# First phase of the experts ends with half 9 instead of half 11; the steps that follow attention are placed anew among the expert blocks

### What is the reference?

```python
x = x + _L0_conv_ref(_gn(x), ...)
t = _to_tokens(x)
t = t + _L1_attn_ref(_ln_t(t), ...)   # 8 heads, window of 65, layer norm, linear + relu, layer norm
t = t + _L1_ffn_ref(_ln_t(t), ...)
...
def _L1_ffn_ref(x, Wr, br, ln_g, ln_b, W1, b1, W2, b2):
    logits = xt @ Wr + br
    probs = jax.nn.softmax(logits, axis=-1)
    top_p, top_idx = jax.lax.top_k(probs, TOP_K)           # TOP_K = 2 of 8
    weights = top_p / top_p.sum(axis=-1, keepdims=True)
    xn = (xt - mu) * jax.lax.rsqrt(var + LN_EPS)
    xe = xn[None, :, :] * ln_g[:, None, :] + ln_b[:, None, :]
    h = jax.nn.gelu(jnp.einsum('end,edh->enh', xe, W1) + b1[:, None, :], approximate=False)
    y = jnp.einsum('enh,ehd->end', h, W2) + b2[:, None, :]
    ...
    out = (weights[:, :, None] * sel).sum(axis=1)
```

### What was edited?

The first phase now holds halves 0 to 9 (88 blocks), the second halves 10 to 15 (56 blocks); 144 blocks in all, as before. Halves are routed in eight groups of two; six groups (halves 0 to 11) are routed from the attention beats, of which the sixth takes its places and labels only among the expert blocks, where its rows are also stored. Half 12 is turned upright in the beats. The first table is made at beat 60 instead of 62. 80 blocks are unrolled on TensorE, ScalarE and VectorE, 88 on GpSimd. Among the blocks the steps have new numbers, reaching to block 65; `squares2`, `close`, `choose`, `mark`, `place` and `totals` are cut into parts, and VectorE does some parts ahead of a block's copies and some between the copies and the bias. GpSimd's tick before each store of a block goes in the unrolled blocks, and its sends take two of three blocks instead of one of two. The second pad stores follow the load of block 79 instead of block 87.

```diff
-SPLIT = 12
+SPLIT = 10
...
-    PARTS = [(h, h + 1) for h in range(0, 10, 2)] + [(10,), (11,), (12, 13), (14, 15)]
+    PARTS = [(h, h + 1) for h in range(0, NS, 2)]
     GRP = len(PARTS)
-    GA = GRP - 2
-    UNROLLED = 88
-    FOLD = {52: 0, 53: 1, 55: 2, 57: 3, 58: 4, 59: 5, 60: 6, 61: 7}
+    GA, GB = SPLIT // 2, 6
+    UNROLLED = 80
+    FOLD = {52: 0, 53: 1, 54: 2, 56: 3, 57: 4, 58: 5, 60: 6, 61: 7}
+    LISTED = 60
...
     def turn_beat(h):
-        return 7 + US * h + (8 if h < 10 else 7 if h == 10 else 5)
+        return 7 + US * h + (8 if h < 12 else 7)
...
# SyncE
-                with sp.Fori(1, UNROLLED // NBX) as i:
+                with sp.Fori(1, PBLOCKS[0] // NBX - 1) as i:
                     for j in range(NBX):
                         sp.wait_ge(gone[j], i * 16)
                         load(0, i * NBX + j, j)
                 pads(1)
...
# GpSimd
                 def pick(ph, b, j):
-                    pool.wait_ge(e_ticked, b)
-                    pool.wait_ge(weighted, b + 1)
-                    nc.gpsimd.tensor_tensor(e_tick[:, 1:2], e_tick[:, 0:1], e_tick[:, 0:1], ALU.add)\
-                      .then_inc(e_ticked, 1)
+                    if isinstance(b, int):
+                        pool.wait_ge(weighted, b + 1)
+                    else:
...
                 def between(s):
-                    if s == 8:
-                        root(GA)
-                    if s == 11:
-                        power_of(GA)
-                    if s == 20:
-                        root(GA + 1)
-                    if s == 23:
-                        power_of(GA + 1)
-                    if 20 <= s < 52 and s % 2 == 0:
-                        send_one(GA, (s - 20) // 2)
-                    if 52 <= s < 84 and s % 2 == 0:
-                        send_one(GA + 1, (s - 52) // 2)
+                    if s == 17:
+                        power_of(6)
+                    if s == 38:
+                        root(7)
+                    if s == 47:
+                        power_of(7)
+                    for g, start in ((5, 4), (6, 28), (7, 56)):
+                        if start <= s < start + 24 and (s - start) % 3 < 2:
+                            send_one(g, (s - start) // 3 * 2 + (s - start) % 3)
...
# TensorE, the steps among the blocks
-                        upright_tail(12)
+                        upright_tail(13)
...
-                    if s == 5:
-                        upright_tail(13)
-                    if s == 6:
+                    if s == 8:
                         pe.wait_ge(kept2, 15)
                         var2(14)
...
-                    if s == 9:
+                    if s == 15:
                         pe.wait_ge(inverted2, 2 * 14 + 1)
                         linear(15)
-                        upright_tail(14)
-                    if s == 12:
+                    if s == 18:
                         pe.wait_ge(clipped, 16)
                         centre2(15)
...
-                    if s == 17:
+                    if s == 28:
+                        upright_tail(14)
+                    if s == 34:
                         upright_tail(15)
-                    if s == 25:
-                        pe.wait_ge(route, routed(GA) + 9)
-                        counts(GA + 1, p_m)
-                    if s == 40:
-                        pe.wait_ge(route, routed(GA + 1) + 9)
+                    if s == 49:
+                        pe.wait_ge(route, routed(6) + 9)
+                        counts(7, p_m)
+                    if s == 64:
+                        pe.wait_ge(route, routed(7) + 9)
                         lists(1, p_m)
...
# VectorE
                 def step(s, j):
-                    for back, stage in ((0, copy_x), (0, copy_w), (2, add_bias)):
-                        if not isinstance(s, int) or 0 <= s - back < BLOCKS:
-                            stage(s - back, (j - back) % NBX)
-
-                def between(s):
+                    whole = not isinstance(s, int)
+                    if whole or s < BLOCKS:
+                        copy_x(s, j)
+                        copy_w(s, j)
+                    if not whole:
+                        behind(s)
+                    if whole or s >= 2:
+                        add_bias(s - 2, (j - 2) % NBX)
+
+                def ahead(s):
...
                 for s in range(UNROLLED):
-                    between(s)
+                    ahead(s)
                     step(s, s % NBX)
```

More of the change, by code:

```diff
@@ L1062, in turn_beat @@
     def turn_beat(h):
-        return 7 + US * h + (8 if h < 10 else 7 if h == 10 else 5)
+        return 7 + US * h + (8 if h < 12 else 7)
     def turned_at(t):
-        found = [h for h in range(SPLIT) if turn_beat(h) == t]
+        found = [h for h in range(13) if turn_beat(h) == t]
         return found[0] if found else None
@@ L1071, in beat_of @@
     def beat_of(g, what):
-        last = PARTS[g][-1]
-        steps = (0, 1, 2, 3, 4) if last < 10 else (0, 1, 2, 2, 3) if last == 10 else (1, 1, 2, 2, 3)
-        return turn_beat(last) + 2 + steps[what]
+        return turn_beat(PARTS[g][-1]) + 2 + what
     def group_at(t, what):
-        found = [g for g in range(GA) if beat_of(g, what) == t]
+        found = [g for g in range(GB) if beat_of(g, what) == t]
         return found[0] if found else None
-    def late(g):
-        return g in (GA - 2, GA - 1)
-    SHARES = [4 if len(PARTS[g]) > 1 else 2 if PARTS[g][-1] < 11 else 1 for g in range(GA)]
+    SHARES = [4] * GB
     def centred_at(t):
@@ L1355, in complete @@
                     for j in range(2):
-                        sp.wait_ge(sent[j], 16 * 2 * TPC * (NS if ph else SPLIT) // 2)
+                        sp.wait_ge(sent[j], 16 * 2 * TPC * len([h for h in range(NS if ph else SPLIT) if h // 2 % 2 == j]))
                 def load(ph, b, j):
@@ L1377, in _ @@
                 pads(1)
-                with sp.Fori(UNROLLED // NBX, PBLOCKS[0] // NBX) as i:
+                with sp.Fori(PBLOCKS[0] // NBX - 1, PBLOCKS[0] // NBX) as i:
                     for j in range(NBX):
@@ L1414, in rows @@
                     for k in range(a, a + tiles(g)):
[L1415 to L1420, removed]
+                        nc.gpsimd.tensor_scalar(pay[1][:, k, 0:P], pay[0][:, k, 0:P], inv[:, 1, k:k + 1],
+                                                nb[:, k:k + 1], ALU.mult, ALU.add).then_inc(paid, 1)
                         nc.gpsimd.tensor_scalar(pay[0][:, k, 0:P], pay[0][:, k, 0:P], inv[:, 1, k:k + 1],
@@ L1424, in paid_by @@
                 def paid_by(g):
-                    return sum(tiles(i) * (1 if late(i) else 2) for i in range(g + 1))
+                    return sum(2 * tiles(i) for i in range(g + 1))
                 def send(g, part):
@@ L1457, in send_one @@
                         pool.wait_ge(labelled, g * 2 + 2)
-                        pool.wait_ge(rowed, (g - GA + 1) * NT)
+                        pool.wait_ge(paid, paid_by(min(g, GB - 1)))
+                        if g >= GB:
+                            pool.wait_ge(rowed, (g - GB + 1) * NT)
                         nc.gpsimd.tensor_tensor(tick[:, 1:2], tick[:, 0:1], tick[:, 0:1], ALU.add)\
@@ L1522, in _ @@
                         send(g, 0)
-                for b in range(UNROLLED):
+                for b in range(PBLOCKS[0]):
                     between(b + 2)
                     pick(0, b, b % NBX)
-                with pool.Fori(UNROLLED // NBX, PBLOCKS[0] // NBX) as i:
-                    for j in range(NBX):
-                        pick(0, i * NBX + j, j)
                 with pool.Fori(PBLOCKS[0] // NBX, BLOCKS // NBX) as i:
@@ L1588, in emptied @@
                         pe.wait_ge(refolded, FOLD[t] + 1)
+                    if t == LISTED:
+                        pe.wait_ge(final, 2)
                 def scores(t):
@@ L1986, in layers, with log_spread, exp_spread @@
                         act.activation(nsq[:], p_s[:, 2], ACT.Ln, bias=eps[:]).then_inc(n_logged, 1)
+                def log_spread(g):
+                    act.wait_ge(noted, noted_by(g + 1))
+                    act.activation(inv[:, :, ring(g)], spread[:, :, ring(g)], ACT.Ln).then_inc(logged, 1)
+                def exp_spread(g):
+                    act.wait_ge(logged, g + 1)
+                    act.activation(inv[:, :, ring(g)], inv[:, :, ring(g)], ACT.Exp, scale=-0.5).then_inc(rooted, 1)
                 def roots(t):
@@ L2011, in roots @@
                         act.activation(ex[:, 0:n], dif[:, 0:n], ACT.Exp).then_inc(power, 1)
[L2012 to L2018, removed]
                 first_square(0)
@@ L2077, in between @@
                         copy_out(NU - 2)
-                    if s == 2:
+                    if s == 1:
                         copy_out(NU - 1)
                         clip(14)
+                    if s == 3:
+                        lift_tail(13)
                     if s == 4:
-                        lift_tail(12)
+                        squares2(14)
```

(206 more changed lines are left out.)

55 lines of the change are left out of this document (27 added, 28 removed).

### Where does the old version spend its time?

How to read it: one execution, slowest core, us unless ns; L and a number is a source line. 1 busy time by engine, 2 the same in 40 slices (tenths; PEclk the granted TensorE clock), 3 DMA queues, 4 the chain that set the end, 5 groups by cost and what they waited for, 6 DMA issues and landing times. The chain is left out here.

```text
span 1456.5 us, 41454 instructions
## 1 busy us (share of the span) xinstructions
PE 1187.2 (82%) x13530; PEld 800.8 (55%) x13531; DVE 987.3 (68%) x2345; ACT 766.0 (53%) x1992; POOL 728.1 (50%) x840
## 2 busy tenths in 40 slices
PE   3982599999999997999888888877666889979944
PEld 1542244444444444566555555565455889879943
DVE  4996889888888844667777777777345654434425
ACT  1221455545454524788676765654454566647730
POOL 3000387777878870112456555457134678735530
PEclk9996699999999998999998999986988899989975
DMA  3001000000000004111121121212111222222219
GB/s 127 0 0 44 4 0 1 0 0 0 0 0 0 0 8 131 43 44 30 29 75 40 41 56 41 60 44 84 60 29 34 61 73 84 82 61 66 68 60 318
DMA packets 69651, 69.09 MB, mean 47 GB/s; under 512 B 13791, under 2 KB 58719, under 8 KB 69111
## 3 DMA queue, kind: packets, MB, share of 16 engines
q1 hardware_dynamic: 58487, 44.70, 11.4%
q0 software_dynamic: 8704, 18.11, 3.7%
q10 hardware_dynamic: 2304, 4.20, 0.7%
HBM read 31.49 MB, written 24.61 MB: 39 GB/s over the span
## 5 line engine op out<-in xcount | busy, mean ns | idle before, releaser
L2064 ACT ACTIVATE XA<-a_ps,e_b 128x128 f32<-128x128 f32 x576 | 164.8, 369 | 143.5 <-PE a_ps L1697 142.9
L1907 ACT ACTIVATE a_E<-a_E,a_nm 128x96 f32<-128x96 f32 x512 | 148.7, 363 | 94.5 <-DVE a_nm L2175 94.5
L477 POOL TENSOR_TENSOR s_pc<-s_wide,VP 128x512 f32<-128x512 f32 x112 | 143.0, 1277 | 61.2 <-ACT s_wide L556 55.4
L1697 PE MATMUL a_ps<-XA 128*128 128x128 f32 x1152 | 161.0, 285 | 5.4 <-DVE XA L2396 5.3
L1707 PE MATMUL a_pt<-e_shared,XA 128*128 x1152 | 163.0, 286 | 2.0 <-ACT XA L2064 1.3
L710 PE MATMUL s_pbc<-s_AT,s_sel 120*128 120x512 bf16 x400 | 134.7, 387 | 32.9 <-ACT s_wide L556 17.5
L1471 POOL DMA_INDIRECT picks<-XA x144 | 143.0, 993 | 35.0 <-issue 25.0
L468 POOL TENSOR_TENSOR s_acc<-s_acc,s_pb 128x512 f32<-128x512 f32 x112 | 142.2, 1270 | 22.1 <-DVE s_pb L639 21.7
L1697 PEld LDWEIGHTS a_ps<-XA 128*128 128x128 f32 x1152 | 146.2, 199 | 10.9 <-issue 10.3
L721 PE MATMUL s_pout<-s_pa,s_opT 128*128 128x512 f32 x288 | 149.9, 601 | 0.0
L1707 PEld LDWEIGHTS a_pt<-e_shared,XA 128*128 128x128 f32 x1152 | 145.9, 199 | 4.7 <-issue 3.0
(11 more groups left out here) (299 smaller groups left out, 2451.1 us busy)
## 6 DMA issues: line engine op xcount, KB each, us to landing
a_V<-a_VT SPq DMA_DIRECT2D x176, 68.0 KB
XA<-slots SPq DMA_DIRECT2D x144, 66.0 KB, 1.8
c_y<-picks SPq DMA_DIRECT2D x16, 512.0 KB, 6.0
X<-in_x SPq DMA_DIRECT2D x8, 512.0 KB, 7.9
out<-c_o ACTq DMA_DIRECT2D x16, 256.0 KB
picks<-XA POOLq DMA_INDIRECT x144, 2.3
slots<-in_c_pad SPq DMA_DIRECT2D x32, 66.0 KB
e_w<-in_w SPq DMA_DIRECT2D x1, 2048.0 KB
```

The costliest lines, as they stand in the source:

```text
L477: nc.gpsimd.tensor_tensor(prod_c[k][:].rearrange("p (a b) -> p a b", a=HALF), wide[k][:].rearrange("p (a b) -> p a b", a=HALF), window(n, ...
L1697: last = pe.matmul(p_h[j % 2][:, q * P:(q + 1) * P], w1s[j % 2][:, q * P:(q + 1) * P], xT[j % 2], start=True, stop=True)
L1907: act.activation(E[t % 2][:, o, :], E[t % 2][:, o, :], ACT.Exp, bias=nm[:, t % 2, o:o + 1]).then_inc(powered, 1)
L2064: ins = act.activation(hT[j % 2][:, q * P:(q + 1) * P], p_h[j % 2][:, q * P:(q + 1) * P], ACT.Gelu, bias=ew.b1[:, bass.ds(e, 1), q:q + 1]. ...
```

### How fast was the old version?

| what | value |
|---|---|
| time, median of 3 runs (lowest to highest) | 1461.31 us (1450.32 to 1463.06) |
| time of the profiled execution | 1458.28 us |
| its span | 1456.5 us |
| TensorE busy | 1187.2 us (82%) |
| VectorE busy | 987.3 us (68%) |
| ScalarE busy | 766.0 us (53%) |
| GpSimd busy | 728.1 us (50%) |
| mean granted TensorE clock | 0.911 |

### Faster or slower?

Run time went down by 3.7%.

| what | before | after |
|---|---|---|
| time, median of 4 runs (lowest to highest) | 1458.62 us (1450.32 to 1463.06) | 1404.03 us (1402.9 to 1406.41) |
| ratio, 95% interval | | 0.9634 [0.9586, 0.9683] |
| span of the profiled execution | 1456.5 us | 1401.7 us |
| mean granted TensorE clock | 0.911 | 0.934 |

What follows compares the result with a forecast made beforehand. Attention beats were taken to set the time up to about 1025 us, then the expert blocks, slowed by waits between in-order queues. Gains of 31 + 4 + 5 = 40 us took 1461 to 1421 us, range 1393 to 1453.

Steps and rivals of the forecast that it cites:

- Half of 63 us back in the blocks, 31 us: Expert blocks from 1030 to 1180 us: 63 us above the later pace, of which half, 31 us, was counted back.
- Three means for it: Expert blocks: steps behind ready results, half 12's turning into attention beats, copies between routing pieces; together 31 us.
- 4 us at the switch from attention to the blocks, by earlier loads: At the switch: pad stores go out before attention ends, block loads start earlier, and 4.32 us of waiting go.
- 5 us in the last beats, 1 us a beat: Last attention beats, 10 us each: groups of single halves leave, estimated 1 us each over five, 5 us.
- GpSimd's tick off the path: GpSimd's row stores: one tick less per store is off the path, so no gain was counted.
- The second pad stores keep their stall: Load queue: second pad stores still stand ahead of eight loads, so the stall stays and no gain was counted.
- The strongest way to the other side: Expert blocks: mixing costs per block, 24 more at 1.5 us, 36 us, time 1488 us; chance of slower 0.07.

### Why the prediction came out in its range, and where its terms were off

The prediction gave 1421 us with a range of 1393 to 1453 us; the kernel takes 1404.03 us. The forecast was a gain of 40 us, the measured one is 54.6 us. The main cause of it is the placing of the last halves' layer norms and routing behind results that are already there. On the kernel before, with the split and the groups of halves kept, the new block numbers and the cut steps that go with them brought the first blocks (0 to 41) from 148.1 to 110.7 us and the kernel from 1453.71 to 1424.03 us (ratio 0.9792); in its profiled execution 6.3 us of this were gained in attention beats 0 to 56 and 12.8 us lost again in blocks 41 to 78. With the steps put back to about their old numbers in the kernel after, blocks 0 to 41 went from 109.7 to 126.0 us, and TensorE's wait for VectorE's copy of a block's input came back with 12.4 us. The second cause is VectorE's routing of halves 10 and 11, most of which left the last attention beats: with 10.8 us of small instructions, whose results nothing uses, put there on VectorE in the kernel after, beats 56 to 63 went back from 49.7 to 67.5 us and the kernel from 1404.03 to 1421.0 us (against the kernel before, run beside each: from 0.9634 to 0.9769).

- **Half of 63 us back in the blocks, 31 us.** The prediction took the blocks between 1030 and 1180 us to stand 63 us above the later pace and counted on half. The mechanism held, and the size too: blocks 0 to 41 are 38.4 us shorter, blocks 41 to 78 8.1 us longer, together 30.3 us. That the two meet the 31 us so closely is partly luck, as the half was taken without a row that gives it. The prediction left the second part out: the same routing steps, now among blocks 41 to 65, cost something there (2.3 us a block against 2.1). In the first part VectorE's waits for layer norms and routing went in full, the excess did not: a block there still takes 2.7 us.
- **Three means for it.** The prediction named the later block numbers, half 12's turning moved into the beats, and the routing in pieces around a block's copies. The first carries it. With all pieces put ahead of the copies again the kernel took 1402.38 us, no slower than the 1404.03 us of the change. The turning of half 12 in the beats is not needed for it either, since the kernel with the new numbers and the old split kept that turning among the blocks and had 110.7 us where the change has 109.7.
- **4 us at the switch from attention to the blocks, by earlier loads.** The mechanism is there: the pad stores, which write the pad rows of the buffer sorted by expert, end before the last beat, the first blocks' loads follow beat 63 by 1.3 us where it was 10.3 us, and TensorE's 4.3 us of waiting for them are gone. The size was off in this execution: the gap from beat 63 to the first block shrank by 1.0 us, from 16.5 to 15.5. In two other kernels with the same attention code, the one with the steps put back and the one with all pieces ahead of the copies, it was 13.1 and 13.7 us, so the term came out between 1.0 and 3.4 us.
- **5 us in the last beats, 1 us a beat.** This term was mis-sized. Beats 56 to 63 went from 66.0 to 49.7 us, 16.3 us; in those two kernels they took 54.8 and 53.1 us, so the gain is 11.2 to 16.3 us. The prediction read 10 us a beat (they took 9.4) and counted on the groups of single halves leaving; VectorE lost 9.8 us of work there (47.2 to 37.3 us busy), since the places and labels of halves 10 and 11 went too. With nothing changed on the kernel before but these two halves routed as one group, VectorE lost 4.9 us and the beats 4.9 us. The rest went along with TensorE's clock, 0.70 before and 0.84 to 0.93 in the three with this code: nearly the same matmuls took 52.6 us before and 39.0 to 44.5 us after. The prediction had no term for the clock.
- **No term at all for beats 0 to 56.** They gave 5.1 us, with the new order of VectorE's place computation, the step that finds each token's place among its expert's rows.
- **GpSimd's tick off the path.** This is the one-element instruction ahead of each row store that the change drops, and the prediction gave it nothing. Agrees: the kernel with the new numbers and the tick kept had nearly the same first blocks (110.7 us against 109.7).
- **The second pad stores keep their stall.** They still stand ahead of eight block loads in SyncE's queue, and the prediction expected no gain there. Held: the block behind them came 11.5 us after the one ahead of it before, and 11.1 us after.
- **The strongest way to the other side** was a price of mixing routing into blocks, paid per block, 36 us for 24 more blocks. There is such a price, but it is 8.1 us in blocks 41 to 78, and 12.8 us in the kernel with the new numbers and the old split.

ScalarE's table loads are a small part. The page "ScalarE: Activation LUTs" of the Trainium skill, section "Table sets: the hidden batching unit", says that one set holds both the logarithm and the exponential, so that one load serves both; its section "What ACT_TABLE_LOAD costs" gives about 1283 ns for a load. The trace agrees on the cost, 1.28 us each. Before, the two layer norms among the blocks loaded a table for the logarithm and another for the exponential, four loads; after, where the kernel names the common set ahead of each pair, one load each, two. That is 2.6 us of ScalarE; as the kernel with the steps put back had the two loads as well and lost 16.3 us in blocks 0 to 41, they are not the main thing.

What stays open: the 5.1 us of beats 0 to 56. All kernels with the new order of the place computation had 377.1 to 380.3 us there, the two with the old order 384.5 and 384.4, but no wait row of VectorE names it, and it was not tried alone. One group's roots, moved from GpSimd to ScalarE together with the new block numbers, were not tried alone either; before, VectorE waited 4.6 us for them. Nor was it tried what slows blocks 41 to 78, the routing on VectorE or the two stores in three blocks on GpSimd, or whether GpSimd's stores of halves 10 and 11 (41.3 us busy in beats 56 to 63 before, 26.7 after) would have held the beats back too if VectorE's work alone had been taken out.

### What carries over to other kernels?

Where side work is threaded through a loop on engines that run in order, a step placed before its operand is ready stops the loop's own work behind it; moving such steps some iterations later, with nearly the same instructions, gave 37 us in blocks 0 to 41 here and cost 13 us of it further on. Count what a chain of small instructions adds to the iteration it stands in: 24 of them, each waiting for the one ahead, took 5.4 us on VectorE, and two such chains made seven beats 12.7 to 17.8 us longer. When a phase is shortened, look at what opens the next one: one chain taken out of the last beats alone gave no time at all, since the loads of the next phase then waited for the last stores.

### What did the runs show of the hardware that was not expected?

TensorE's granted clock moved a good deal within one stage although its work hardly changed: with 1041 to 1053 matmuls in beats 56 to 63 its mean was 0.93, 0.87 and 0.84 in three kernels of the same attention code (49.7, 53.1 and 54.8 us), 0.77 with 10.8 us of other work on VectorE, and 0.70 before. These are means over the two levels of 1.2 and 2.4 GHz. TensorE's busy share of the stretch does not order them: 78% to 81% in the three, 70% with the other work on VectorE, 80% before. In beats 60 and 61, which hold that other work (971.93 to 998.40 us), the clock was 0.73 and 0.53, and TensorE was busy for 14.1 of the 26.5 us; in the same two beats of the kernel after it was 0.77 and 1.00. So 10.8 us of VectorE cost 12.7 to 17.8 us of beats, and TensorE's busy time rose with it, to 47.6 us from 39.0 to 44.5. How much of that is clock alone was not measured by itself.
